# Writing out the 14 looped passes of a batch pipeline (cross attention and a gated low-rank feed-forward)

## What was changed

The hardware loop over passes 1 to 14 becomes a loop of Python, so that each engine's program holds its 14 bodies one behind the other. A `Turn` without a register gives batch indices and semaphore counts as constants. No operation, tile, transfer or order is changed.

```diff
@@ -195,8 +195,8 @@
         def turns(eng, body):
 
             body(Turn(None, 0), None, True)
-            with eng.Fori(0, B - 2) as i:
-                body(Turn(i, 1), Turn(i, 0), True)
+            for i in range(B - 2):
+                body(Turn(None, i + 1), Turn(None, i), True)
             body(Turn(None, B - 1), Turn(None, B - 2), False)
             body(None, Turn(None, B - 1), False)
```

## The computation

```
def xattn(q, k, v, Wq, Wk, Wv, Wo, bo, g):          # 8 heads of 64
    qh = softmax(Wq q, over the 64 of a head) * 64**-0.5
    kh = softmax(Wk k, over the 2048 columns)
    vh = Wv v
    context = einsum('bhdn,bhen->bhde', kh, vh)
    out = einsum('bhde,bhdn->bhen', context, qh)
    out = Wo out + bo
    return out / max(norm over the 256 rows, 1e-12) * g * sqrt(256)

def ffn(tokens, gate_w, lora_A, lora_B):            # a token is a row of 2048
    gate_probs = softmax(tokens @ gate_w.T); top 2 of 8 experts, renormalised
    out = sum_e w[e] * (tokens @ lora_A[e].T @ lora_B[e].T)     # rank 64

x = x + xattn(layernorm(x), ctx, ctx, ...)
x = x + ffn(layernorm(x), ...)
```

## The kernel as it stood

| | |
|---|---|
| measured, median of 3 (lowest to highest) | 2485.28 us (2483.89 to 2486.71) |
| the profiled execution, its own time | 2485.34 us |
| its span | 2483.5 us |
| instructions in the span | 43668 |
| TensorE matmul busy | 2203.8 us (89%) |
| VectorE busy | 1724.5 us (69%) |
| GpSimd busy | 1158.3 us (47%) |
| ScalarE busy | 1129.7 us (45%) |
| chain of work that ended last, by share | PE 62%, DVE 22%, issue 5%, DMA 4% |
| instruction DMA queue | 169 packets, 2.77 MB |
| granted TensorE clock, mean | 0.953 of full speed |

### One profiled run, no edit

How to read it: one execution, slowest core, us unless ns; L and a number is a source line. 1 busy time by engine, 2 the same in 40 slices (tenths; PEclk the granted TensorE clock), 3 DMA queues, 4 the chain that set the end, 5 groups by cost and what they waited for, 6 DMA issues and landing times.

```text
span 2483.5 us, 43668 instructions
## 1 busy us (share of the span) xinstructions
PE 2203.8 (89%) x17264; PEld 1492.5 (60%) x17264; DVE 1724.5 (69%) x2599; ACT 1129.7 (45%) x1521; POOL 1158.3 (47%) x802
## 2 busy tenths in 40 slices
PE   5689899898998989899898998989989898998986
PEld 2456657576564756657566565765647566575764
DVE  5677858577685776757677685776757767576762
ACT  5445444444444444454454544444444444444430
POOL 0263644616355252654626446163553626446263
PEclk8899999999999999999899999999999999999998
DMA  9356664746756566565746656566565756656450
GB/s 290 97 127 137 136 120 111 145 102 136 136 121 135 109 149 128 124 123 118 148 109 136 122 116 139 106 148 120 127 128 111 157 124 132 120 115 150 74 126 35
DMA packets 695685, 315.72 MB, mean 127 GB/s; under 512 B 668880, under 2 KB 669264, under 8 KB 687184
## 3 DMA queue, kind: packets, MB, share of 16 engines
q1 hardware_dynamic: 695504, 312.86, 58.5%
HBM read 111.48 MB, written 33.55 MB: 58 GB/s over the span
## 4 chain that ended last, share of the span: by engine, by line
PE 62%; DVE 22%; issue 5%; DMA 4%; ACT 3%; POOL 2%; SPq 1%; POOLq 0%; DVEq 0%; ACTq 0%
PE ps L857 16%; PE ps L858 16%; PE ps L859 16%; DVE kx L587 6%; PE ps L905 4%; PE ps L901 4%; PE ps L902 4%; DVE qmx L719 4%; DMA kq<-kx 4%; DVE qsum L725 4%; DVE x2t L739 1%; DVE ct_m L826 1%; ACT ke L465 1%; DVE ct_m L816 1%; SPq L252 1%
## 5 line engine op out<-in xcount | busy, mean ns | idle before, releaser
L356 POOL TENSOR_TENSOR ke<-ke,qmx 128x1024 f32<-128x1024 f32 x128 | 243.6, 1903 | 511.1 <-DVE qmx L719 511.1
L587 DVE SCALAR_TENSOR_TENSOR kx<-ke,kx 128x1024 f16<-128x1024 f32 (+1 forms) x192 | 369.9, 1927 | 86.5 <-DMA kq<-kx 42.7
L857 PE MATMUL ps<-ct_m,kq 128*128 128x256 f16 x1024 | 295.2, 288 | 83.0 <-DVE ke L760 83.0
L362 POOL TENSOR_TENSOR ke<-ke,qrcp 128x1024 f32<-128x1024 f32 x128 | 337.7, 2639 | 5.0 <-DVE qrcp L729 5.0
L857 PE MATMUL ps<-kq,ct_m 128*128 128x128 f16 (+1 forms) x1536 | 315.2, 238 | 21.4 <-ACT ke L440 13.9
L857 PE MATMUL ps<-xh,wb 128*128 128x256 f16 x1024 | 280.5, 274 | 59.3 <-DVE x2t L739 56.3
L858 PE MATMUL ps<-kq,ct_m 128*128 128x128 f16 (+1 forms) x1536 | 315.2, 238 | 0.0
L859 PE MATMUL ps<-kq,ct_m 128*128 128x128 f16 (+1 forms) x1536 | 314.3, 238 | 0.0
L465 ACT ACTIVATE ke<-ps 128x1024 f32<-128x1024 f32 x128 | 131.0, 1024 | 373.2 <-PE ps L859 373.2
L858 PE MATMUL ps<-ct_m,kq 128*128 128x256 f16 x1024 | 295.3, 288 | 0.0
L859 PE MATMUL ps<-ct_m,kq 128*128 128x256 f16 x1024 | 294.4, 288 | 0.0
(11 more groups left out here) (151 smaller groups left out, 5439.4 us busy)
## 6 DMA issues: line engine op xcount, KB each, us to landing
stage<-in_x SPq DMA_DIRECT2D x32, 1024.0 KB, 5.7
x2t<-in_xt SPq DMA_DIRECT2D x64, 512.0 KB, 5.9
out<-x2t SPq DMA_DIRECT2D x64, 512.0 KB, 4.5
stage<-in_ctx SPq DMA_DIRECT2D x30, 1024.0 KB, 5.4
wb<-in_aT SPq DMA_DIRECT2D x1, 4096.0 KB, 16.8
x2t<-in_bT SPq DMA_DIRECT2D x2, 2048.0 KB, 15.7
kq<-kx SPq DMA_TRANSPOSE x256, 4.4
stage<-in_ctx SPq DMA_DIRECT2D x3, 512.0 KB, 6.5
```

Source lines behind the costliest of these rows:

```text
L356: nc.gpsimd.tensor_tensor(e, e, m, ALU.subtract).then_inc(q_sub, 1)
L362: nc.gpsimd.tensor_tensor(e, e, r, ALU.mult).then_inc(q_nrm, 1)
L587: return nc.vector.scalar_tensor_tensor(out=out_, in0=raw, scalar=scale, in1=high, op0=ALU.mult, op1=ALU.subtract)
L857: nc.tensor.matmul(acc, l_hi, r_hi, start=first, stop=False)
```

## Timing with the edit

Faster: a run takes 3.5% less time than it did.

The kernel with the 14 passes written out took 2398.96 us, the median of 4 runs (2398.66 to 2400.70); the kernel before, 2485.99 us (2483.89 to 2486.86) in the 4 runs beside it. The ratio is 0.965 (95% interval 0.964 to 0.967): 87 us less. The prediction had said 2401 us, within 2391 to 2418.

What follows compares the result with a forecast made beforehand. TensorE, busy 89% of the span, was taken to bound the kernel. Removing 13 jumps at 6.45 us each saves 84 us, so 2485.3 - 84 = 2401 us, within 2391 to 2418.

Steps and rivals of the forecast that it cites:

- The waits that issue ended are the jump's: Ahead of the first key matmul of a pass: 13 TensorE waits, 60.1 us in total, read as the 13 jumps' price.
- The price of a jump: At the first TensorE handover with a jump: 9.54 us against 2.59 us without, so 6.95 us, 4.9 waiting and 2.1 slow clock.
- 6.45 us a pass: Passes entered through a jump take 150.2 us, the one without 143.7 us; 6.45 us each reaches the end, 84 us for 13.
- Constants in place of register counts: Throughout the written-out passes: constants replacing register counts gain little, as TensorE does not wait for the counts elsewhere.
- The other side: Code fetching keeps one 5 to 6 us gap per pass and adds gaps on other engines: about 2490 us; chance of slower 0.02.

## Afterwards

### Why the prediction was right

**The main cause.** The looped program of TensorE stood still for 4.6 us after each of its 13 jumps back, until the code at the head of the pass had been brought in, and then ran the next eight or nine matmuls at half clock. Together that cost 6.5 us for each jump on average. With TensorE alone written out, and the other four engines looping, the kernel took 2397.3 us against 2485.8 us, all of the gain; with the other four written out and TensorE looping, it took 2486.4 us, none of it. That it is the missing code shows twice. In the trace of the looped kernel TensorE's branch lasts 6.3 to 7.1 us at each jump back, with one packet of its instruction queue within it. And a kernel that keeps every loop, jump and register count and only announces the jump at the head of the pass has no gap at the handover, and takes 2412.7 us.

**"The waits that issue ended are the jump's."** The prediction read the 13 waits ahead of the first key matmul of a pass, which nothing in the profile ends, as the price of the 13 jumps back. Right. All 13 are gone after the change, and the last matmul of one pass and the first of the next stand 0.03 us apart (328.15 and 328.18). The Trainium skill ("Runtime: NRT & Kernel Launch", section "Instruction fetch mechanics") states that instructions come in blocks of 16 KiB through a DMA queue of the sequencer, fetched ahead in sequence only, and that a taken branch to a block that is not at hand stalls until that block is fetched. The trace agrees for TensorE: its instruction queue q8 moved 2.77 MB in 169 packets, 16.4 KB each, and one of them lies in each of the 13 stalls. On q14, the queue of the other four engines, the packets were 8.2 KB each, half of that. A jump also costs fetches: 169 packets with TensorE looping and 135 with TensorE written out, 2.6 more for each jump.

**The price of a jump, 4.9 us of waiting and 2.1 us of slow clock.** Right in its parts for the first jump, which is the one that was read. The waiting was 60.1 us for 13 jumps, 4.6 us each. For the clock, the key matmuls behind the first jump started 0.43 us apart, the 1.2 GHz level (granted clock 0.50), after TensorE had been idle for 4.9 us; after the change the twelve of them take 2.59 us throughout, the 2.4 GHz level.

**Of the 6.95 us of the jump that was read, 6.45 us a pass reach the end.** Right in the sum, but not because 0.5 us is given back later in the pass. The first jump is the dearest of the 13: measured like it, from the last matmul of a pass to the first hidden-layer matmul of the next, they cost 5.7 to 6.95 us more than the 2.6 us of a handover without a jump, 6.5 us on average and 84.7 us together. All of that reaches the end. The size came out a little small, by 4.6 us of 88.5. The prediction took the one looped pass that is entered without a jump, 143.7 us, as the model of a straight one. The straight passes turned out at 143.4 us on average, so each of the 13 gave 6.8 us and not 6.45: 88.5 us and not 84. What the 13 passes gave beyond the 84.7 us of the handovers, 3.8 us, stands mostly late in the pass, where TensorE waits for VectorE ahead of the attention output: those waits fell from 83.0 to 80.2 us in total. The tail behind the loop took some back, 204.7 us from the last handover to the end against 203.1 us, and the start 0.6 us. The spans add up: 88.5 + 0.3 (the first pass) - 0.6 - 1.6 = 86.6 us, from 2483.5 to 2396.9 us.

**"Constants in place of register counts are worth little."** Right as far as it can be seen: the first looped pass, where only this changed, went from 143.7 to 143.5 us.

**The other side, that code which is never repeated brings stalls of its own.** It did not happen. No wait that "issue" ended is among TensorE's large ones after the change, and the four other engines written out beside a looping TensorE left the time where it was, ratio 1.000 (0.999 to 1.001).

**Why the other engines could keep their loops.** Their jumps cost next to nothing, even with work waiting behind them. In the looped kernel this does not show, as TensorE's own gap hides it: at the first jump back ScalarE and VectorE were idle for 7.33 and 7.05 us, until the first pair of key tiles came.

```profile
337.72 1.02 ACT L440 ACTIVATE ke<-ps 128x1024 f32<-128x1024 f32 x1 [7.33 <-PE ps L859]
338.77 1.22 DVE L624 TENSOR_REDUCE kmx<-ke 128x1 f32<-128x1024 f32 x1 [7.05 <-ACT ke L440]
```

With TensorE alone written out that gap is gone, and the same two engines, still looping, cross the same jump with 0.37 and 0.09 us between the last instruction of one pass and the first of the next:

```profile
331.26 0.63 ACT L503 ACTIVATE xh<-x2t 128x512 f16<-128x512 f32 x1 [0.59 <-POOL x2t L376]
332.26 1.02 ACT L444 ACTIVATE ke<-ps 128x1024 f32<-128x1024 f32 x1 [0.37 <-PE ps L863]
...
330.69 2.52 DVE L591 SCALAR_TENSOR_TENSOR xh<-x2t,xh 128x512 f16<-128x512 f32 x2 [1.03 <-ACT xh L503]
333.31 1.22 DVE L628 TENSOR_REDUCE kmx<-ke 128x1 f32<-128x1024 f32 x1
```

Where the loop is left, without a jump, it is 0.28 and 0.01 us. The branch itself lasts 0.04 to 0.07 us on these four engines at every jump back, against 6.3 to 7.1 us on TensorE. And no code is fetched for them: the DMA queues of the looped kernel from 294 to 2308 us, which hold all 13 jumps, are q1 and q8, without q14.

```profile
q1 hardware_dynamic: 583872, 254.10, 60.1%
q8 instruction: 146, 2.39, 0.5%
```

Their passes are short. Written out, the 13 further passes of the four engines together took 39 packets of 8.2 KB more, 3 to a pass; TensorE's program took 135 packets of 16.4 KB for 16 batches, 8.4 to a batch. That the length of the pass decides is likely, but no run varied it, and it is not shown.

### What to carry to other kernels

Before writing out a loop, compare a pass that is entered through its jump with one that is entered without: the trace of this looped kernel has both, and the difference, times the jumps, was the gain within 4%. Look at each engine by itself, at the gap ahead of the first instruction of its pass and at the instruction packets in it: here TensorE's jump stalled and those of the other four engines did not, and writing out TensorE alone brought all 87 us. An idle engine at the jump proves nothing either way, as the wait for another engine can hide its own jump. Where the code must stay short, announcing the jump brought 73 us for one instruction on each engine, and moving it into an existing wait 66 us; there the transfer that ends this wait took 1.7 us longer beside the jump.

### What had not been expected of the hardware

- An announced jump costs nothing where it stands, but 0.8 us some 18 matmuls later, once in each of 13 passes (10.6 us in total).
- The same kind of jump lasted 6.3 to 7.1 us on TensorE, with 1076 matmuls and as many weight loads to a pass, and 0.04 to 0.07 us on the other four engines (GpSimd has 50 recorded instructions to a pass). Whether the short pass is the reason was not tried.
- TensorE's stall is mostly not the transfer of the code: of the 7.03 us of its first branch, 4.67 us passed before the 16.4 KB packet started, 0.92 us was the packet, and 1.44 us passed behind it. The first part was 4.0 to 4.8 us at the 13 jumps, and 2.0 to 3.1 us in the kernel with the jump moved; what it consists of stays open.
- A DMA transpose of 5.2 us took 6.4 to 7.3 us in all 13 passes in which TensorE jumped while it was on its way, and 5.2 to 5.3 us in the two without a jump. An instruction packet in it without a jump did not do that: 4.7 to 5.3 us in six passes of the written-out kernel.
